# The softmax denominators of a fused attention and expert kernel: one round of ones for two heads, and one more addition on VectorE

## What was changed

GpSimd's sums of four heads are kept apart. In the eighth step of each unit, behind the splitting of the maxima, VectorE adds the last pair of tiles (128x1024) of the unit before into that unit's `pool_sum` (`fold`). The round of ones then takes the two halves of the `pool_sum` of two heads, four matmuls as before, in the tenth step of every second unit only. ScalarE copies the result once for two heads, and the moves of the sums go in the same rhythm; the counts of the semaphores follow.

```diff
--- before.py
+++ after.py
@@ -53,6 +53,7 @@
 SUM_AT = 2 * (SUM_VISIT + 1)
 O_STEP = 3
 COUNT_STEP = 5
+FOLD_STEP = 7
 POOL_FIRST = 4
 POOL_LAST = 14
 POOL_STEPS = POOL_LAST - POOL_FIRST
@@ -453,11 +454,11 @@
         unused = sb("unused", [P, 2 * BLK])
         max_parts = [sb(f"max_parts{n}", [P, 2, TPB], F32R) for n in range(2)]
         probs = [sb(f"probs{n}", [P, 2 * BLK]) for n in range(PAIRS)]
-        pool_sum = [sb(f"pool_sum{n}", [P, 2 * BLK]) for n in range(2)]
+        pool_sum = [sb(f"pool_sum{n}", [P, 2 * BLK]) for n in range(HPI)]
         acc_copy = [sb(f"acc_copy{n}", [P, BLK]) for n in range(2)]
-        sum_copy = [sb(f"sum_copy{n}", [P, BLK]) for n in range(2)]
+        sum_copy = sb("sum_copy", [P, BLK])
         acc_parts = [sb(f"acc_parts{n}", [P, 4, BLK]) for n in range(2)]
-        sum_parts = [sb(f"sum_parts{n}", [P, 5, BLK // HD]) for n in range(2)]
+        sum_parts = [sb(f"sum_parts{n}", [P, 3, BLK // HD]) for n in range(2)]
         first_parts = [sb(f"first_parts{n}", [P, 2, BLK // HD]) for n in range(2)]
         weighed = sb("weighed", [P, BLK])
         sums = sb("sums", [P, BLK // HD])
...
@@ -572,9 +573,11 @@
                 sp.wait_ge(acc_copied, u + 1)
                 move(acc_copy[n], acc_parts[g], v, HD, acc_moved[n])
 
-            def move_sums(v, n, g, copied_sums):
+            def move_sums(v, g, copied_sums):
                 sp.wait_ge(exp_done, copied_sums)
-                move(sum_copy[n], sum_parts[g], v, 1, sum_moved[n])
+                for c in range(4):
+                    w = v + c // 2
+                    sp.dma_start(sum_parts[g][w * HD:(w + 1) * HD, c % 2, :], sum_copy[c * HD:c * HD + 1, :]).then_inc(sum_moved, 16)
 
             def move_first(u, v, n, g):
                 sp.wait_ge(factor_ready, u + 1)
@@ -595,8 +598,8 @@
                 if not (last and s == H - 1):
                     place_maxima(u + 1, (v + 1) % HPI, 1 - n)
                     move_first(u + 1, (v + 1) % HPI, 1 - n, (s + 1) // HPI % 2)
-                if not first:
-                    move_sums(before, 1 - n, turn_before, sum_event(u - 1) + 1)
+                if not first and s % 2 == 0:
+                    move_sums((s - 2) % HPI, turn_before, sum_event(u - 1) + 1)
                 if last and s <= KC:
                     load_shared(s)
                 if isinstance(b, int) and b == 0:
...
@@ -650,8 +653,8 @@
                     pool.wait_ge(exp_done, event(u, 2 * (POOL_FIRST + i) + 1, first) + 1)
                     if i >= 2:
                         pool.wait_ge(pool_step, u * POOL_STEPS + i - 1)
-                    before = probs[POOL_FIRST] if i == 1 else pool_sum[n]
-                    pool.tensor_tensor(pool_sum[n][:, :], before[:, :], probs[POOL_FIRST + i][:, :], ALU.add).then_inc(pool_step, 1)
+                    before = probs[POOL_FIRST] if i == 1 else pool_sum[v]
+                    pool.tensor_tensor(pool_sum[v][:, :], before[:, :], probs[POOL_FIRST + i][:, :], ALU.add).then_inc(pool_step, 1)
                     if i == POOL_SCALES and v == 1 and not (early and turn == 0):
                         scale(b * TURNS + turn - 1, (turn - 1) % TURNS, b * TPB if turn == 1 and not early else None)
@@ -676,13 +679,14 @@
                     act.wait_ge(acc_moved[n], 64 * half_of(u, n))
                 act.activation(acc_copy[n][:, :], ps_acc[:, :], ACT.Copy).then_inc(acc_copied, 1)
 
-            def copy_sums(u, n, at, place, group):
+            def copy_sums(pairs, at, place, group):
+
                 if group is not None:
                     act.wait_ge(sum_merged, group - 1)
                 act.wait_ge(s_done, at + 1)
-                if not (isinstance(u, int) and u < 2):
-                    act.wait_ge(sum_moved[n], 64 * half_of(u, n))
-                act.activation(sum_copy[n][:, :], ps_s[:, place, :], ACT.Copy).then_inc(exp_done, 1)
+                if not (isinstance(pairs, int) and pairs < 1):
+                    act.wait_ge(sum_moved, 64 * pairs)
+                act.activation(sum_copy[:, :], ps_s[:, place, :], ACT.Copy).then_inc(exp_done, 1)
 
             def half_of(u, n):
@@ -718,13 +722,16 @@
                         copy_acc(u - 1, 1 - n, group)
                     if j == PAIRS - LEAD + 1 and not (last and s == H - 1):
                         find_factor(u + 1, 1 - n)
+                    if j == PAIRS - 1 and not first:
+                        act.wait_ge(folded, u)
                     for m in range(2):
                         kt = 2 * j + m
-                        if kt == SUM_AT and not first:
-                            copy_sums(u - 1, 1 - n, sum_event(u - 1), SUM_PLACE, group)
+                        if kt == SUM_AT and s % 2 == 0 and not first:
+                            fresh = s % HPI == 2 and not (isinstance(b, int) and b == 0 and s < 2 * HPI)
+                            copy_sums(b * (H // 2) + s // 2 - 1, sum_event(u - 1), SUM_PLACE, b * TURNS + s // HPI if fresh else None)
                         act.wait_ge(s_done, event(u, kt, first) + 1)
                         act.activation(probs[j][:, m * BLK:(m + 1) * BLK], ps_s[:, place_of(kt, first), :],
-                                       ACT.Exp, scale=SCALE).then_inc(exp_done, 1)
+                                       ACT.Exp, scale=SCALE).then_inc(exp_done, 2 if s % 2 and kt == SUM_AT - 1 else 1)
                         ahead, jj = (1, j + LEAD) if j < PAIRS - LEAD else (2, j + LEAD - PAIRS)
                         if m == 0 and j % GP == VISIT and not (last and s + ahead >= H):
                             w, parity = s + ahead, (n + ahead) % 2
...
@@ -760,12 +767,12 @@
                 else:
                     pe.wait_ge(max_done, u * REDUCES + reduced(i - 4))
 
-            def score(u, v, kt, first):
+            def score(u, v, kt, first, events=1):
                 e = event(u, kt, first)
                 if not first or kt >= RING:
                     pe.wait_ge(exp_done, e - RING + 1)
                 pe.matmul(ps_s[:, place_of(kt, first), :], k_ext[:, kt * P:(kt + 1) * P],
-                          q_ext[v][:, :], start=True, stop=True).then_inc(s_done, 1)
+                          q_ext[v][:, :], start=True, stop=True).then_inc(s_done, events)
 
             def weigh_group(g):
@@ -777,16 +784,13 @@
                                          start=(g == 0 and r == 0), stop=(g == GROUPS - 1 and r == GP // 2 - 1))
                 last.then_inc(group_weighed, 1)
 
-            def add_weights(u, n, at, place):
+            def add_weights(u, v, at, place):
 
                 pe.wait_ge(exp_done, at - RING + 1)
-                pe.wait_ge(pool_step, (u + 1) * POOL_STEPS)
-                halves = [probs[kt // 2][:, (kt % 2) * BLK:(kt % 2 + 1) * BLK] for kt in range(2 * POOL_LAST + 2, KT)]
-                halves += [pool_sum[n][:, m * BLK:(m + 1) * BLK] for m in range(2)]
-                for i, moving in enumerate(halves):
-                    c = i % 4
-                    last = pe.matmul(ps_s[HD * c:HD * (c + 1), place, :], v_ext[:, 0, HD:2 * HD], moving,
-                                     start=(i < 4), stop=(i >= len(halves) - 4))
+                pe.wait_ge(folded, u + 1)
+                for c in range(4):
+                    moving = pool_sum[v + c // 2][:, (c % 2) * BLK:(c % 2 + 1) * BLK]
+                    last = pe.matmul(ps_s[HD * c:HD * (c + 1), place, :], v_ext[:, 0, HD:2 * HD], moving, start=True, stop=True)
                 last.then_inc(s_done, 1)
 
             def project_tile(i, bank):
@@ -808,7 +812,7 @@
                                 pe.wait_ge(q_loaded[(v + 2) % HPI], 48 * (b * TURNS + (s + 2) // HPI + 1))
                             free_bank(u + ahead, 2 * jj + m)
                             max_product((v + ahead) % HPI, 2 * jj + m)
-                        score(u, v, 2 * j + m, first)
+                        score(u, v, 2 * j + m, first, 2 if s % 2 and 2 * j + m == SUM_AT - 1 else 1)
 
                     if step == VISIT and group == 0 and not first:
                         weigh_group(GROUPS - 1)
@@ -820,8 +824,8 @@
                         weigh_group(0)
                     elif step == VISIT and group:
                         weigh_group(group - 1)
-                    if j == SUM_VISIT and not first:
-                        add_weights(u - 1, 1 - n, sum_event(u - 1), SUM_PLACE)
+                    if j == SUM_VISIT and s % 2 == 0 and not first:
+                        add_weights(u - 1, (s - 2) % HPI, sum_event(u - 1), SUM_PLACE)
                     if j == O_STEP and s in O_UNITS and not (isinstance(b, int) and b == 0):
                         pe.wait_ge(att_ready, b * TURNS)
                         pe.wait_ge(acc_copied, u)
...
@@ -864,6 +868,12 @@
                 ve.tensor_reduce(max_parts[n][:, 1, :].bitcast(F32), neg_parts[:, :, 0:2], AX.X, ALU.add).then_inc(parts_ready, 1)
                 ve.tensor_reduce(below[n][:, :], neg_parts[:, :, 0::2], AX.X, ALU.add).then_inc(below_ready, 1)
 
```

(24 more changed lines are left out.)

## The computation

```python
h = _layernorm(x, axis=-1) * (1 + ca) + sa
qkv = h @ w_attn
q = qkv[..., :H * hd].reshape(B, T, H, hd).transpose(0, 2, 1, 3)        # 16 heads of 32
k = qkv[..., H * hd:(H + 1) * hd].reshape(B, T, 1, hd).transpose(0, 2, 1, 3)
v = qkv[..., (H + 1) * hd:].reshape(B, T, 1, hd).transpose(0, 2, 1, 3)
...
scores = jnp.matmul(q, jnp.swapaxes(k, -1, -2)) * hd ** (-0.5)           # T = 4096
attn = jax.nn.softmax(scores, axis=-1)
out = jnp.matmul(attn, v)
out = out.transpose(0, 2, 1, 3).reshape(B, T, E)
return out @ w_out
```

## Where the time went without the edit

| | |
|---|---|
| median of 3 runs | 4500.63 us (4497.01 to 4501.44) |
| profiled execution, its own time | 4501.28 us |
| profiled execution, span | 4499.3 us |
| mean granted TensorE clock | 0.981 of full |
| PE busy | 4330.7 us, 96% |
| POOL busy | 3432.4 us, 76% |
| DVE busy | 3104.3 us, 69% |
| ACT busy | 3097.3 us, 69% |
| L654, POOL additions, x1152 and x128 | 2385 and 2393 ns each |
| L851, DVE maximum of 1024 elements, x512 | 1214 ns each |
| L726, ACT exponentials, x4096 | 608 ns each |

### One profiled run, no edit

How to read it: one execution, slowest core, us unless ns; L and a number is a source line. 1 busy time by engine, 2 the same in 40 slices (tenths; PEclk the granted TensorE clock), 3 DMA queues, 4 the chain that set the end, 5 groups by cost and what they waited for, 6 DMA issues and landing times. The chain is left out here.

```text
span 4499.3 us, 76142 instructions
## 1 busy us (share of the span) xinstructions
PE 4330.7 (96%) x21176; PEld 2639.1 (59%) x21176; DVE 3104.3 (69%) x5374; ACT 3097.3 (69%) x6476; POOL 3432.4 (76%) x1797
## 2 busy tenths in 40 slices
PE   6869999999999999999999999999999969999998
PEld 4546666666566666666666665666666535444566
DVE  4558888888788888887887888888888622522222
ACT  1339988899889888988998898889889823100111
POOL 1329999999899989998999999899989920287011
PEclk9979999999999999999999999999999979999999
DMA  4221111011011001100110110011111022232464
GB/s 148 91 87 42 46 45 34 21 39 25 22 39 25 22 21 44 23 23 21 42 25 22 39 24 22 21 42 25 36 34 39 19 70 68 79 116 83 165 181 105
DMA packets 235837, 233.33 MB, mean 52 GB/s; under 512 B 138045, under 2 KB 138045, under 8 KB 234880
## 3 DMA queue, kind: packets, MB, share of 16 engines
q1 hardware_dynamic: 209744, 186.73, 14.5%
q0 software_dynamic: 14848, 17.12, 1.7%
q10 hardware_dynamic: 10800, 24.25, 1.5%
HBM read 132.17 MB, written 86.07 MB: 49 GB/s over the span
## 5 line engine op out<-in xcount | busy, mean ns | idle before, releaser
L654 POOL TENSOR_TENSOR pool_sum<-pool_sum,probs 128x1024 f32<-128x1024 f32 x1152 | 2747.7, 2385 | 107.4 <-POOL pool_sum L654 1.3
L726 ACT ACTIVATE probs<-ps_s 128x512 f32<-128x512 f32 x4096 | 2127.5, 608 | 301.0 <-PE ps_s L767 277.0
L853 DVE TENSOR_REDUCE chunk_max<-ps_max 128x1 f32<-128x512 f32 x3072 | 1924.8, 681 | 461.4 <-PE ps_max L752 453.0
L752 PE MATMUL ps_max<-k_ext,q_ext 96*128 96x512 f32 x4096 | 1762.3, 432 | 42.3 <-issue 16.2
L752 PEld LDWEIGHTS ps_max<-k_ext,q_ext 96*128 96x128 f32 x4096 | 1265.4, 309 | 644.0 <-ACT unused L701 431.5
L767 PE MATMUL ps_s<-q_ext,k_ext 98*128 98x512 f32 x4096 | 1640.8, 401 | 1.2 <-ACT probs L726 1.0
L775 PE MATMUL ps_acc<-probs,v_ext 128*32 128x512 f32 x8192 | 991.7, 602 | 1.0 <-ACT probs L726 1.0
L767 PEld LDWEIGHTS ps_s<-q_ext,k_ext 98*128 98x128 f32 x4096 | 793.3, 194 | 22.1 <-ACT probs L726 12.2
L851 DVE TENSOR_REDUCE chunk_max<-ps_max 128x1 f32<-128x1024 f32 x512 | 621.4, 1214 | 32.2 <-PE ps_max L752 31.6
L701 ACT ACTIVATE unused<-ps_max,first_bias 128x1024 f32<-128x1024 f32 x512 | 570.9, 1115 | 20.0 <-ACT first_bias L697 2.0
L775 PEld LDWEIGHTS ps_acc<-probs,v_ext 128*32 128x32 f32 x8192 | 214.6, 109 | 498.3 <-issue 497.1
(11 more groups left out here) (180 smaller groups left out, 2951.3 us busy)
## 6 DMA issues: line engine op xcount, KB each, us to landing
acc_parts<-acc_copy SPq DMA_DIRECT2D x512, 64.0 KB, 2.0
q_ext<-q_part SPq DMA_DIRECT2D x384, 64.0 KB, 1.9
q_part<-early SPq DMA_DIRECT2D x16, 1024.0 KB, 5.6
x_ring<-x SPq DMA_DIRECT2D x64, 256.0 KB, 2.7
wg<-in_L_ffn_w_gate_dram SPq DMA_DIRECT2D x16, 704.0 KB, 5.2
wu<-in_L_ffn_w_up_dram SPq DMA_DIRECT2D x16, 704.0 KB, 7.4
xg<-blank SPq DMA_DIRECT2D x16, 529.0 KB, 3.2
slot_rows<-xg SPq DMA_DIRECT2D x16, 529.0 KB, 3.9
```

The lines of the kernel that those rows point to most:

```text
L654: pool.tensor_tensor(pool_sum[n][:, :], before[:, :], probs[POOL_FIRST + i][:, :], ALU.add).then_inc(pool_step, 1)
L726: act.activation(probs[j][:, m * BLK:(m + 1) * BLK], ps_s[:, place_of(kt, first), :], ACT.Exp, scale=SCALE).then_inc(exp_done, 1)
L752: pe.matmul(ps_max[:, i % 4, :], q_ext[n][0:QROWS, :].rearrange("r (p j) -> r p j", j=TPB)[:, :, j], k_ext[0:QROWS, part * BLK:(part + 1) ...
L853: ve.tensor_reduce(chunk_max[n][:, t, part - 1:part], ps_max[:, i % 4, :], AX.X, ALU.max).then_inc(max_done, 1)
```

## Timing with the edit

New time over old: 1.1101, so slower.

The changed kernel takes 4993.78 us (median of 4 runs, 4991.62 to 4999.62) against 4499.93 us before: a ratio of 1.1101, with a 95% interval of 1.1087 to 1.1115. That is 494 us slower, where 170 us slower was forecast.

A forecast was written before the change was run, and what follows sets the result against it. The prediction took a loop through TensorE, ScalarE and VectorE to bound the stage. The addition's 127 x 1.45 = 184 us, less about 10 for saved rounds, gave 4670 us, range 4635 to 4770; 0.91 for slower.

The forecast's parts named there:

- the loop, not TensorE's work, sets the time: In the stage, TensorE's next product waits for ScalarE's sum, which waits for VectorE's maximum: 398 waits in 2600 us.
- The prediction allowed the rounds some 10 us: Tenth step: dropping the round of ones in every second unit saves at most 0.1 or 0.2 us there.
- The rival: TensorE's work sets the pace; 64 rounds of up to 0.96 us go, 61 us, about 4440 us; chance of faster 0.06.
- the place of the addition is on the path, with all its length: On VectorE between the splitting and the next maximum, all of the addition lengthens the loop, in 127 units.
- the price of the addition: VectorE's 1024-element addition: about 1.22 us like the maximum, some tenths more beside GpSimd's adding; 1.45 us estimated.
- a doubled addition: VectorE's addition takes 2.4 us in every unit, giving 4800 us; no chance of its own stated.
- The sum: Whole kernel: 127 x 1.45 = 184 us for the addition, less about 10 us for the dropped rounds.

## Afterwards

### Why the prediction was wrong in size and right in direction

**What the loss is made of.** A loop through three engines sets the pace: TensorE waits for the bank that ScalarE's sum reads, and that sum waits for VectorE's maximum. Into it an addition of 2.44 us was put 127 times. Three steps between kernels divide the 494 us. With an instruction of 1.22 us in the addition's place, a maximum that reads one SBUF tile, the kernel took 4641 us: 141 us for a length of 1.22 us on the loop. With the addition itself, and throw-away matmuls on TensorE in the time of its wait, it took 4767 us: 126 us more, for the addition's waiting for GpSimd. The changed kernel, without those matmuls, takes 4994 us: 226 us for the fall of TensorE's clock after the longer wait. The first two steps are not pure, as the kernel with the one-tile maximum still ran 109 us of its stage at half clock, against 27 in the kernel before and in the one with throw-away matmuls, and 556 in the changed one. If half clock costs alike in all of them, some 35 us of the 141 are the clock's (226 x 82 / 529, an estimate), and the first two steps are about 106 and 161 us. So the clock is the largest part, and which of the other two is larger stays open.

**Right: the loop, not TensorE's work, sets the time.** The prediction read this from TensorE's weight load, which waited for ScalarE's sum nearly once per four steps, while TensorE itself was shown 96% busy. A kernel that has the round of ones for two heads but no addition, and leaves the last pair of tiles out of the sum, confirmed it: half of all rounds and copies were gone, and it took 4500.09 us against 4500.48 us. The prediction allowed the rounds some 10 us; they were worth nothing that can be measured. The rival, that TensorE's work sets the pace and 64 rounds come off at up to 0.96 us each, is refuted.

**Right: the place of the addition is on the path, with all its length.** Before the change VectorE went from the splitting of the maxima to the next maximum of two first chunks without a pause. With the addition between them, the time from the maximum of first chunks ahead of it to the one behind it grew from 6.66 to 9.12 us (medians). About a tenth of this comes back in the next such interval (0.26 us), which the prediction had left out.

**Wrong: the price of the addition.** It was put at 1.45 us, from another VectorE addition of two SBUF tiles, of half the size, that was stretched only now and then (median 0.69 us, longest 1.35). But of its 32 executions 25 ran with no arithmetic on GpSimd at all. The addition took 2.44 us. Three records show why. In the last unit, with GpSimd done, it took 1.23 us:

```profile
4121.88 1.23 DVE L875 TENSOR_TENSOR pool_sum<-pool_sum,probs 128x1024 f32<-128x1024 f32 x1 [22.29 <-POOL pool_sum L657]
```

In the other 127 units it ended 1.08 or 1.09 us after the GpSimd addition in flight, whose successor then took 3.14 to 3.23 us instead of 2.39. And a maximum with one SBUF operand in the same place took 1.22 us and stretched nothing; nor was it the addition's writing to SBUF, as an addition of a PSUM and an SBUF tile in the kernel before, 28 times begun beside GpSimd's additions, never took over 0.693 us. GpSimd is busy for most of this stage (3029 of the 3600 us from 500 to 4100), and its additions in each unit start after ScalarE's exponentials. So the new addition met one of them at about the same point in most units, with 1.10 to 1.53 us still to go in the middle eight tenths of them: the wait was the rule and not an exception to be averaged. The prediction named this case, a doubled addition at 4800 us, but left it outside its range; it should have been the likeliest. The Trainium skill says in SBUF — State Buffer, Who interferes with whom, that a VectorE instruction with two SBUF inputs contends with a GpSimd instruction that reads SBUF, and that one with at most one SBUF input does not, outside the modes that use two ports; and in SBUF: two separate sides, that whichever of the two starts first has the shared port pair for its whole length. The addition agrees, with 2.44 us against 1.22. The smaller addition that the price was taken from agrees only in part: of its seven executions beside a GpSimd multiplication (TENSOR_SCALAR) three took 0.96, 0.97 and 1.35 us, but four took 0.70 to 0.72 against 0.69 alone, and no run shows why.

**Missing: TensorE's clock.** The sum priced the longer wait of TensorE, but put what follows it at nothing. In a unit in the middle of the stage TensorE stood for 2.98 us, and from about a microsecond after it had resumed, its products took 0.63 us instead of 0.39 or 0.40, at a mean granted clock of 0.59 over the 4 us that followed. Over the stage the granted clock was 0.92, against 1.00 before. When TensorE was given throw-away matmuls for the time of the wait, the clock stayed at 1.00 and the time fell from 4994 to 4767 us. With the measured length the sum would have stood at 4500 + 127 x 2.44 = 4810 us, and at 4777 us less the 0.26 us per unit that comes back: close to the 4767 us with the clock whole. The other 226 us up to 4994 are the clock's.

### What to carry to other kernels

When an engine's busy share is high but its waits recur once per loop, look for the loop: work taken from the busy engine is worth nothing where another chain ends with it, and work put on that chain counts in full. An addition of two SBUF tiles on VectorE beside a GpSimd that adds all the time should be priced with the wait for GpSimd's instruction in flight, and with that instruction's successor delayed; here this doubled it, from 1.23 to 2.44 us. And a new wait of TensorE is not priced by its length alone: see what the granted clock does after it, and if the wait can't be avoided, filling it with throw-away matmuls can be the cheaper way.

### What was unexpected of the hardware

More work made the kernel faster: two or three rounds of throw-away matmuls per unit, 318 rounds in 127 units, took 226 us off, because the granted clock stayed at 1.00. And one standstill of TensorE of up to 3 us per unit of 30 us was enough to hold TensorE at half clock for about a sixth of the stage (556 of 3600 us), about twice the time that it stood waiting there (189 us in 86 waits from 800 to 3400 us, so some 280 us in 127 units, an estimate).
